# Weight rounding by GpSimd in quads 4 and 5, weights turned between the scores of the last quad, projection bias added to x

## What was changed

The three raw weights are all loaded in quad 2. VectorE computes the block scales of three pieces in quad 3 and of three in quad 4. GpSimd normalises, rounds (in three instructions where VectorE used two) and scales back three pieces in quad 4 and three in quad 5. In the last quad, from step 26 on, 14 groups of transposes stand as further events between the scores, and VectorE copies them out of the spare banks, multiplying the down weights by their gate as it does so. The gates and the gated projection weights are computed from step 24. The gated projection bias is kept on all partitions and GpSimd adds it to the tile of `x` in the feed-forward loop; the three-row matmul, the split of the bias and its three transfers are gone. The first two tiles of the feed-forward phase are loaded in the last quad, and the waits for all of the attention's output move behind them.

```diff
-            wproj=sb("wproj", [P, CT, C]), brow=sb("brow", [1, C]), gab3=sb("gab3", [3, B, C], BF16),
+            wproj=sb("wproj", [P, CT, C]), wproj_g=sb("wproj_g", [P, B, CT, C]),
+            bias=sb("bias", [P, C]), gab=sb("gab", [P, B, C]),
+            xt=sb("xt", [P, 2, C]), yt=sb("yt", [P, 2, C]),
+            y_in=[keep.enter_context(nc.semaphore(f"y_in{i}")) for i in range(2)],
+            x_in=[keep.enter_context(nc.semaphore(f"x_in3{i}")) for i in range(2)],
+            y_out=[keep.enter_context(nc.semaphore(f"y_out{i}")) for i in range(2)],
...
-def weight_moves(kept, wgT, wuT, wdT):
+def turned_weights(kept):
+
+    spare2, size, full = kept["spare2"], CT * I, len(IW)
+    wdT_g = spare2[:, 0:B * full * C].rearrange("p (b k c) -> p b k c", b=B, k=full)
+    at = B * full * C
+    wgT = spare2[:, at:at + size].rearrange("p (k i) -> p k i", k=CT)
+    wuT = spare2[:, at + size:at + 2 * size].rearrange("p (k i) -> p k i", k=CT)
+    return wgT, wuT, wdT_g
...
-RAW_AT = 24
-
-
-SCALE_AT = {3: 0, 9: 1, 11: 2, 14: 3, 20: 4, 22: 5}
-NORM_AT = {4: 0, 12: 1, 13: 2, 16: 3, 24: 4, 25: 5}
-BIG_AT = {5: 0, 13: 1, 15: 2, 17: 3, 25: 4, 27: 5}
-ROUND_AT = {6: 0, 14: 1, 16: 2, 18: 3, 26: 4, 28: 5}
-BACK_AT = {7: 0, 15: 1, 17: 2, 19: 3, 27: 4, 29: 5}
-GATES_AT, ROW_AT = 30, 32
+RAW_QUADS, RAW_AT = (2,), {18: 0, 22: 1, 26: 2}
+
+
+SCALE_QUADS, PIECE_QUADS = (3, 4), (4, 5)
+SCALE_AT = {10: 0, 18: 1, 34: 2}
+NORM_AT, BIG_AT, ROUND_AT = {12: [0], 24: [1, 2]}, {14: 0, 27: 1, 28: 2}, {15: 0, 28: 1, 29: 2}
+GATES_AT = 24
+MOVE_FROM, MOVES = 26, 2 * 2 * CT + 3 * CT
...
+    if kind == "last":
+        wanted += [(MOVE_FROM * SLOTS + 3 * i, ("move", i)) for i in range(MOVES)]
...
+                    if kind == "last" and (what, which) == ("y", NG - 2):
+                        sp.wait_ge(y_out[0], 16 * (2 * LAST + 1))
+                        for b in range(B):
+                            sp.dma_start(kept["yt"][:, b, :], y_dram[b, 0:P, :]).then_inc(kept["y_in"][b], 16)
+                            sp.dma_start(kept["xt"][:, b, :], x[b, 0:P, :]).then_inc(kept["x_in"][b], 16)
...
+                        elif what == "move":
+                            if which == 0:
+                                pe.wait_ge(quantised, len(pieces))
+                            for part, at, w in moves[which][1]:
+                                tr = pe.transpose(banks[0:moves[which][0], bank, at:at + w], part, identf[0:w, 0:w])
+                            tr.then_inc(wt_mm, 1)
...
+                    elif what == "move":
+                        rows, _, width, copies = moves[which]
+                        dve.wait_ge(wt_mm, which + 1)
+                        if which == 0:
+                            dve.wait_ge(gates_ok, 2)
+                        for dst, gate in copies:
+                            turned = banks[0:rows, bank, 0:width]
+                            if dst.ndim == 3:
+                                turned = turned.rearrange("p (k n) -> p k n", n=P)
+                            if gate is None:
+                                ins = dve.tensor_scalar(dst, turned, SHRINK * SHRINK, None, ALU.mult)
+                            else:
+                                ins = dve.scalar_tensor_tensor(out=dst, in0=turned, scalar=SHRINK * SHRINK, in1=gate,
+                                                               op0=ALU.mult, op1=ALU.mult)
+                        ins.then_inc(ring_read, 1)
...
-                if kind == "last":
-                    if s in ROUND_AT:
-                        weight_round(dve, own, ROUND_AT[s])
-                    if s in SCALE_AT:
-                        weight_scale(dve, own, SCALE_AT[s])
-                    if s == GATES_AT:
-                        gates(dve, own)
+                if kind == "last" and s == GATES_AT:
+                    gates(dve)
+                if G in SCALE_QUADS and s in SCALE_AT:
+                    weight_scale(dve, SCALE_AT[s] + len(pieces) // 2 * (G - SCALE_QUADS[0]))
...
-        def weight_scale(dve, chain, i):
-            src, nb, xn, big, xk, am, scale, inv = piece(i)
+        def piece(i):
+
+            rows, src = pieces[i]
+            n = src.shape[1]
+            return src, [small[0:rows, i, k, 0:n // QB] for k in range(3)], [wide[0:rows, i % 2, k, 0:n] for k in range(3)]
+
+        def weight_scale(dve, i):
+            src, (am, scale, inv), _ = piece(i)
+            chain = Chain(dve, scale_own, 2 * i)
+            if i == 0:
+                for u in range(2):
+                    dve.wait_ge(kept["parts_out"][u], 16 * 2 * CT * NG)
+                    dve.wait_ge(kept["v_out"][u], 16 * NG)
             dve.wait_ge(raw_in, 48)
             chain(dve.tensor_reduce(am, blocks(src), AX.X, ALU.max, apply_absolute_value=True))
             chain(dve.tensor_scalar(scale, am, GROW / 6.0, 1e-12 * GROW, ALU.mult, ALU.max))
             dve.reciprocal(inv, scale).then_inc(scaled, 1)
 
+        def widen(ap):
+            return ap.unsqueeze(2).to_broadcast([ap.shape[0], ap.shape[1], QB])
+
         def weight_normalise(pool, i):
-            src, nb, xn, big, xk, am, scale, inv = piece(i)
+            src, (am, scale, inv), (xn, top, xk) = piece(i)
             pool.wait_ge(scaled, i + 1)
-            need(pool, rounded, i - 1)
+            need(pool, quantised, i - 1)
             pool.tensor_tensor(blocks(xn), blocks(src), widen(inv), ALU.mult).then_inc(normed, 1)
 
         def weight_big(act, i):
-            src, nb, xn, big, xk, am, scale, inv = piece(i)
+            src, _, (xn, top, xk) = piece(i)
             act.wait_ge(normed, i + 1)
-            need(act, rounded, i - 1)
-            act.activation(big, xn, ACT.Abs, scale=UP * BELOW).then_inc(magic, 1)
-
-        def weight_round(dve, chain, i):
-            src, nb, xn, big, xk, am, scale, inv = piece(i)
-            dve.wait_ge(magic, i + 1)
-            need(dve, quantised, i - 1)
-            chain(dve.scalar_tensor_tensor(out=xk, in0=big, scalar=FLOOR, in1=xn, op0=ALU.max, op1=ALU.subtract))
-            dve.scalar_tensor_tensor(out=xk, in0=big, scalar=FLOOR, in1=xk, op0=ALU.max, op1=ALU.subtract)\
-               .then_inc(rounded, 1)
-
-        def weight_back(pool, i):
-            src, nb, xn, big, xk, am, scale, inv = piece(i)
-            pool.wait_ge(rounded, i + 1)
+            act.activation(top, xn, ACT.Abs, scale=UP * BELOW).then_inc(magic, 1)
+
+        def weight_round(pool, chain, i):
+            src, (am, scale, inv), (xn, top, xk) = piece(i)
+            pool.wait_ge(magic, i + 1)
+            chain(pool.tensor_scalar(top, top, FLOOR, None, ALU.max))
+            chain(pool.tensor_tensor(xk, top, xn, ALU.subtract))
+            chain(pool.tensor_tensor(xk, top, xk, ALU.subtract))
             pool.tensor_tensor(blocks(src), blocks(xk), widen(scale), ALU.mult).then_inc(quantised, 1)
-
...
+            for b in range(B):
+                dve.tensor_tensor(kept["wproj_g"][:, b, :, :], kept["wproj"][:],
+                                  mod[:, b, 0, :].unsqueeze(1).to_broadcast([P, CT, C]), ALU.mult)
...
-            sp.wait_ge(gab_ok, 1)
-            for t in range(3):
-                sp.dma_start(kept["gab3"][t:t + 1, :, :], gab_parts[:, t, :, :]).then_inc(gab_in, 16)
-            sp.wait_ge(gab_in, 48)
-            for y in y_out:
-                sp.wait_ge(y, 16 * NQUAD * NG // 2)
...
+                    if G in PIECE_QUADS:
+                        done = len(pieces) // 2 * (G - PIECE_QUADS[0])
+                        for i in NORM_AT.get(s, []):
+                            weight_normalise(pool, done + i)
+                        if s in ROUND_AT:
+                            weight_round(pool, piece_chain, done + ROUND_AT[s])
+                    if kind == "last" and s == GATES_AT + 3:
+                        pool.wait_ge(gates_ok, 1)
+                        pool.tensor_tensor(kept["gab"][:], mod[:, :, 0, :],
+                                           kept["bias"][:].unsqueeze(1).to_broadcast([P, B, C]), ALU.mult)
...
-                if not isinstance(s, int) or s < NTILE:
+                if not isinstance(s, int) or 2 <= s < NTILE:
                     need(sp, yT_mm, s - 1)
+                    if isinstance(s, int):
+                        sp.wait_ge(y_out[0], 16 * (2 * NQUAD - 1))
+                    if isinstance(s, int) and s >= 8:
+                        for y in y_out:
+                            sp.wait_ge(y, 16 * 2 * NQUAD)
                     sp.dma_start(yt[:, par, :], y_dram[par, bass.ds(j * P, P), :]).then_inc(y_in[par], 16)
-                if (t := tile(s, par, 1)):
+                if (t := tile(s, par, 1)) and not (isinstance(s, int) and t[0] < 2):
                     n, b = t
...
-            pool.wait_ge(wt_copied, len(moves))
-            for b in range(B):
-                full = NK - 1
-                pool.tensor_tensor(wdT_g[:, b, 0:full, :], wdT[:, 0:full, :],
```

(104 more changed lines are left out.)

22 lines of the change are left out of this document (12 added, 10 removed).

## The computation

```python
mod = (silu(c) @ wmod).reshape(2, 6, 1, -1)
sa, ca, ga, sb, cb, gb = mod[:, 0], ..., mod[:, 5]
ga = (2 * (ga >= 0) - 1) * maximum(abs(ga), 0.25)        # gb likewise
h = layernorm(x) * (1 + ca) + sa
x = x + ga * (attention(h @ w_attn + b_attn) @ w_proj + b_proj)
h = layernorm(x) * (1 + cb) + sb
hq = fp4(h)                     # blocks of 16: scale = max|x| / 6, nearest of 8 magnitudes, times scale
g = silu(hq @ fp4(w_gate).T) * (hq @ fp4(w_up).T)
x = x + gb * (fp4(g) @ fp4(w_down).T)
```

## Where the time went without the edit

| | before |
|---|---|
| time, median of 3 runs | 1349.85 us (1345.46 to 1350.63) |
| the profiled execution: its own time, its span | 1346.6 us, 1344.9 us |
| granted TensorE clock, mean over the span | 0.973 |
| PE busy | 1263.0 us (94%) |
| DVE busy | 1134.6 us (84%) |
| ACT busy | 730.6 us (54%) |
| POOL busy | 300.3 us (22%) |
| last copy of an attention output (ACT) starts | 986.6 us |

### One profiled run, no edit

How to read it: one execution, slowest core, us unless ns; L and a number is a source line. 1 busy time by engine, 2 the same in 40 slices (tenths; PEclk the granted TensorE clock), 3 DMA queues, 4 the chain that set the end, 5 groups by cost and what they waited for, 6 DMA issues and landing times. The chain is left out here.

```text
span 1344.9 us, 43649 instructions
## 1 busy us (share of the span) xinstructions
PE 1263.0 (94%) x18856; PEld 760.5 (57%) x18856; DVE 1134.6 (84%) x2185; ACT 730.6 (54%) x995; POOL 300.3 (22%) x358
## 2 busy tenths in 40 slices
PE   7997799999999999999999999987877999999998
PEld 4654256655655655655556655643344666667665
DVE  3775999999999999999999999998608888888884
ACT  1552066766766766766766766754842333333332
POOL 1553010010010010010010010023432433333332
PEclk9998899999999999999999999997968999999999
DMA  3689131132132131131141131000011111111100
GB/s 94 204 239 247 49 78 32 23 82 53 24 82 53 24 81 53 24 81 32 23 81 32 23 81 32 8 11 5 7 33 32 36 46 36 35 47 35 39 24 20
DMA packets 90501, 75.27 MB, mean 56 GB/s; under 512 B 42200, under 2 KB 83162, under 8 KB 90330
## 3 DMA queue, kind: packets, MB, share of 16 engines
q1 hardware_dynamic: 86618, 69.57, 20.3%
q10 hardware_dynamic: 3712, 3.15, 0.9%
HBM read 47.13 MB, written 25.56 MB: 54 GB/s over the span
## 5 line engine op out<-in xcount | busy, mean ns | idle before, releaser
L842 DVE TENSOR_REDUCE part_max<-banks 128x1 f32<-128x512 f32 (+3 forms) x1120 | 700.2, 672 | 52.6 <-PE banks L771 28.0
L946 ACT ACTIVATE probs<-banks 128x1024 f32<-128x1024 f32 (+3 forms) x640 | 543.0, 898 | 269.2 <-PE banks L795 268.5
L766 PE MATMUL banks<-k_in,q_in 96*32 96x512 bf16 (+3 forms) x5120 | 446.0, 355 | 35.2 <-DVE part_max L842 27.6
L795 PE MATMUL banks<-q_in,k_in 99*32 99x512 bf16 (+3 forms) x5120 | 349.3, 350 | 3.9 <-ACT probs L946 2.5
L741 PE MATMUL banks<-probs,v_in 128*32 128x256 f32 (+2 forms) x4608 | 338.7, 370 | 3.3 <-POOL probs L998 2.6
L766 PEld LDWEIGHTS banks<-k_in,q_in 96*32 96x32 bf16 x5120 | 145.7, 96 | 162.2 <-DVE part_max L842 71.3
L998 POOL TENSOR_SCALAR_AFFINE_SELECT probs<-probs 128x512 f32<-128x512 f32 x128 | 81.5, 637 | 685.2 <-ACT probs L946 685.0
L795 PEld LDWEIGHTS banks<-q_in,k_in 99*32 99x32 bf16 x5120 | 130.3, 97 | 100.4 <-ACT probs L946 15.5
L741 PEld LDWEIGHTS banks<-probs,v_in 128*32 128x32 f32 x4608 | 134.0, 111 | 87.1 <-POOL probs L998 8.0
L771 PE MATMUL banks<-mask_q,identb 128*32 128x128 bf16 x2048 | 109.1, 224 | 0.0
L1386 PE MATMUL banks<-wdT_g,h2T 128*128 128x256 f32 (+1 forms) x384 | 94.8, 389 | 4.3 <-ACT h2T L1312 4.3
(11 more groups left out here) (134 smaller groups left out, 1118.1 us busy)
## 6 DMA issues: line engine op xcount, KB each, us to landing
q_in<-q_parts SPq DMA_DIRECT2D x48, 192.0 KB, 3.7
k_in<-k_parts SPq DMA_DIRECT2D x48, 192.0 KB, 3.8
q_parts<-spare SPq DMA_DIRECT2D x16, 384.0 KB, 5.4
k_parts<-spare SPq DMA_DIRECT2D x16, 384.0 KB, 6.0
v_rows<-spare SPq DMA_DIRECT2D x8, 512.0 KB, 6.8
v_stage<-v_rows SPq DMA_DIRECT2D x8, 512.0 KB, 4.3
y_rows<-ys SPq DMA_DIRECT2D x32, 128.0 KB, 2.1
yt<-y_rows SPq DMA_DIRECT2D x32, 128.0 KB, 2.1
```

What stands on the lines that cost most here:

```text
L766: mm = pe.matmul(banks[c:c + STRIP, bank, at:at + keys], q_in[0:KR, first + i, q0 + c:q0 + c + STRIP], k_in[0:KR, first + i, j * GT:j * GT ...
L795: mm = pe.matmul(sT[c:c + STRIP, h, lo:GT], k_in[:, buf * QUAD + h, kt * P + c:kt * P + c + STRIP], q_in[:, buf * QUAD + h, qb * GT + lo:( ...
L842: dve.reduce_max(part_max[:, qb % 2, h0:h0 + nh, t, j:j + 1], banks[:, bank, 0:nh * keys].rearrange("p (h k) -> p h k", h=nh), AX.X).then_ ...
L946: act.activation(probs[:, s % 2, 2 * p:2 * p + 2, lo:GT], sT[:, 2 * p:2 * p + 2, lo:GT], ACT.Exp)\
```

## Measured

The kernel now needs 0.53% less time.

The changed kernel took 1341.67 us (median of 13 runs, 1339.49 to 1343.46), the kernel before 1349.37 us (median of 13, 1345.46 to 1353.01). The ratio is 0.9947, with a 95% interval of 0.9936 to 0.9959: the medians differ by 7.7 us, where 26.5 were forecast. The profiled execution took 1342.39 us, its span is 1340.7 us, with a mean granted clock of 0.978.

A forecast was written before the change was run, and what follows sets the result against it. TensorE was taken to bind late middle quads and the feed-forward loop, VectorE the last quad's first half. Sum: 15 + 8 + 3 + 2 + 6.5 - 5 - 3 = 26.5 us, so 1323 us, range 1311 to 1335.

The forecast's parts named there:

- The first half of the last quad: Last quad's first half, bound by VectorE: would run at the middle quads' pace with the clock back, gaining about 15 us.
- the transposes in its second half: Last quad: 44 transposes push into a stretch that ScalarE nearly fills, cost put at 3 us.
- The seam of the phases: Between the phases: turning and the start after it go, about 8 us; three small transfers with their landing, about 3 more.
- The scale steps in quads 3 and 4: Quads 3 and 4, VectorE with only 6% left: 11.5 us of added work, of which 5 us was let through.
- GpSimd's longer rounding: On GpSimd: the longer rounding finds room between its masks; no cost in the sum.
- Dropping the bias matmul: Feed-forward loop: the matmul holds TensorE about 0.2 to 0.28 us in each of 32 tiles, gain 6.5 us.
- the addition in its place: Feed-forward loop: GpSimd's bias addition is one tile ahead; no cost in the sum.
- GpSimd's fold of the down weights: First feed-forward tile: the fold no longer holds it up, its rstd having begun 2.4 us after its moments; gain 2 us.
- The strongest way to the other side: Quads 3 to 5: scale steps and rounding stall TensorE to 81%, some 20 us each, about 1365 us; slower given 0.03.

## Looking back

### Why the prediction was right about the direction and wrong about the size

The prediction said 1323 us, 26.5 us faster; the kernel became about 7.7 us faster by the medians. The gains that it listed in the last quad and between the phases came, and somewhat more than it said; those of the dropped matmul and of the fold, 8.5 us together, did not show. Two costs that it set at nothing ate most of the rest. The main cause of the measured outcome is that GpSimd's new instructions hold VectorE's instructions: in quads 4 and 5 this costs 10 to 12 us (11.8 and 10.1 us went from these quads in the two kernels in which GpSimd waits for the chain), and in the feed-forward loop, together with the addition's place ahead of the rstd (one over the standard deviation of the tile's rows, for which VectorE waits), the whole gain of the dropped matmul. With only the place of those instructions changed, the same kernel took 1320.22 us instead of 1341.67.

- *The first half of the last quad would gain 15 us, the transposes in its second half cost 3.* Right, and low: the last quad went from 109.32 to 92.38 us, 16.9 us net where the two terms gave 12. Its two middle blocks of scores gained 6.0 and 15.3 us (26.23 to 20.20, 44.45 to 29.18), with the granted clock, 0.89 and 0.82 in two windows of 29 us before, back at 1.00; its last block lost 4.4 (30.34 to 34.72), where 3 were put.
- *The seam of the phases would give 8 + 3 us, by the turning of the weights and the three transfers that go.* Right: 15.26 us between the last attention copy and the first tile's became 4.04, a gain of 11.2.
- *The scale steps in quads 3 and 4 would cost 5 us.* About right: quad 3, which got three of the six and nothing else, took 3.0 us longer; with all the weight instructions cut to 16 columns it was back at 100.75 us. The other three stand in quad 4 among other work and were not measured alone.
- *GpSimd's longer rounding would cost nothing, since it "finds room between its masks".* This step failed. It looked at GpSimd's own waits, and there the rounding does find room. It did not ask what runs on VectorE at the same moment. GpSimd's normalisation began inside the five-instruction chain that every block's maxima go through, and two instructions of 16 columns took 1.87 and 1.85 us instead of 0.17. TensorE, with all banks waiting for VectorE, stood for 2.82 us, and then ran at a granted clock of 0.50 until about 650 us. The same pair met once more in quad 4 and once in quad 5. Quad 4 grew by 12.1 us and quad 5 by 3.9, of which only the scale steps had been counted. With two waits that keep GpSimd off the chain (the normalisations came 0.7 us later, behind it, and the third rounding behind the next one), quads 4 and 5 took 11.8 us less again, with all the work still there.
- *Dropping the bias matmul would give 6.5 us, and the addition in its place would cost nothing, since it "is one tile ahead".* The first half was right and low, the second failed. With the addition left out too, a tile takes 9.63 us instead of 9.99, TensorE busy throughout: 8.9 us in the last 25 tiles, where the prediction had put 6.5 for all 32. But the addition stood ahead of the rstd on GpSimd, and beside VectorE's two-input passes. It made them 0.31 and 0.20 us longer and the rstd's wait 0.23, 0.74 us against VectorE's slack of 0.6. The tile came to 10.06 us. The prediction took the loop to be TensorE's and asked for no row on how far VectorE was behind it; the row was VectorE's wait for TensorE, 10.8 us in 18 tiles. With the addition moved to the end of GpSimd's step a tile took 9.67 us.
- *GpSimd's fold of the down weights held up the first tile by 2 us.* It did: the first rstd now starts 0.1 us after its moments instead of 2.4 us. But the gain does not show in the stage, where the first six tiles pay for the addition as well (44.45 us after, 44.21 before, 40.74 with the addition left out). By an estimate the fold is worth 1.3 us: 3.5 us less without the addition, minus six times the 0.36 us that a tile of the loop gains without matmul and addition.
- *The strongest way to the other side, TensorE at 81% through quads 3 to 5.* It happened in small: stalls of 2.82, 2.09 and 1.29 us came, and behind them a granted clock of 0.50 for 6.8, 3.4 and 3.4 us (643.1 to 649.9, 670.4 to 673.8, 755.7 to 759.2), and not through whole quads. Nor does its 1365 us come out of the prediction's own terms: 60 us more in three quads against 31.5 us of gains left is about 1378 us.

How much of the loss in quads 4 and 5 is the stands and how much the lower clock behind them was not separated by a run made for it. An estimate from the rows above shares it about evenly: 6.2 us of stands, and 6.8 us for 13.7 us at half the clock, if TensorE was the limit there. Their sum is the 13.0 us by which the two quads grew beyond 3.0 us for quad 4's scale steps. Two executions bear it out in part: in both kernels with these waits one VectorE instruction of quad 4 was still held, for 1.94 us. In the one whose clock stayed at 1.00 the quad took 104.81 us, in the other, whose clock fell to 0.50 for 3.4 us, 106.24.

### What to carry to other kernels

When work moves to an engine that has room, look up what the engines that it can hold are doing in that moment, and put it beside instructions that it was not seen to hold, here reductions, and copies out of PSUM. A short chain on which the busiest engine waits is the worst neighbour: six held instructions of 16 columns, together 8.1 us too long, cost this kernel 10 to 12 us, since TensorE stood and then ran at the lower clock. And the slack of the next busiest engine is read from its wait for the engine at the limit (0.6 us a tile of 9.99 here), not from its busy share (87% in that stretch before), which leaves out the gaps between dependent instructions.

### What the hardware did that was not expected

VectorE instructions with one input were held too: the cast L886, 128x16 from float32 to bfloat16, took 1.85 us beside GpSimd's normalisation. The Trainium skill, page "SBUF — State Buffer", section "Who interferes with whom", names casts among the instructions that can, under conditions, take the port pair shared with GpSimd, and the trace agrees for this one. In the feed-forward loop, with the bias addition moved to the end of GpSimd's step, the one-input scale instruction beside it (128x44) took 0.44 us instead of 0.19. The reductions of scores out of PSUM were not held: in the changed kernel, from 480 to 800 us, the 63 that ran beside one of GpSimd's two-input instructions on the weights took 0.63 to 0.69 us, and the 335 beside none of its work on the weights 0.55 to 0.69. Two copies out of PSUM beside such an instruction took 0.20 to 0.21 us, as ten others did.

Not every GpSimd instruction holds for its whole length. Timeline of the changed kernel, GpSimd's one-input maximum beside the chain's two-input subtraction, in quad 4 and in quad 5:

```profile
667.11 2.77 POOL L956 TENSOR_SCALAR spare<-spare 88x1024 f32<-88x1024 f32 x1
667.30 0.89 DVE L887 TENSOR_TENSOR neg<-rem,neg 128x16 bf16<-128x16 f32 x1
...
773.44 1.99 POOL L956 TENSOR_SCALAR spare<-spare 128x704 f32<-128x704 f32 x1
...
774.43 0.17 DVE L885 TENSOR_TENSOR rem<-neg 128x16 f32<-128x16 f32 x1
```

The one that came 0.19 us after the start was held until 1.1 us into GpSimd's 2.77, and the one that came 0.99 us into GpSimd's 1.99 was not held. The cast before that one and the two instructions behind it, all inside the same 1.99 us, took their 0.17 to 0.18 us too. The Trainium skill, in the same section of "SBUF — State Buffer", speaks of the whole instruction; these rows say otherwise for this form, unless GpSimd's recorded span, which is rough, is longer than its work: no run separates the two. And this one-input form is the slower one on GpSimd: 2.77 us for 88x1024, where the two-input multiplication over the same columns took 1.93.
